# A fused perceiver block: the order of the K/V chunks, the split of the experts' first weights, and the banks of the last expert

## What was changed

The chunks of sequences 1 and 2 are projected at step 11 where step 17 was used before; for sequence 3 the steps stay. The split of w1 is made in four pieces of two experts each, all of them later in half a's tail: two pieces after the second normalisation of the attention, one after the third save of the transposed tokens, one after the addition ahead of the GLU's output. `save_po(3, 1)` comes one stage earlier in VectorE's order. The last expert's outputs go to banks 7 (first sequence) and 6 (second), with a signal of their own for each sequence, and TensorE doesn't wait for `expert_used` ahead of them. Each sequence's result is stored by a DMA of its own.

```diff
-        PREPARE = (1, 3, 5, 7, 9, 13, 15, 17, 19, NT - 3, NT - 2, NT - 1)
+        LAST = (NT - 3, NT - 2, NT - 1)
+        PREPARE = {1: (1, 3, 5, 7, 9, 11, 13, 15, 19, *LAST), 2: (1, 3, 5, 7, 9, 11, 13, 15, 19, *LAST),
+                   3: (1, 3, 5, 7, 9, 13, 15, 17, 19, *LAST)}
...
-        BESIDE_PE, SHIFT_DVE, SAVE_DVE, BESIDE_DVE = len(TAIL_PE), 9, 10, 23
+        BESIDE_PE, SHIFT_DVE, SAVE_DVE, BESIDE_DVE = len(TAIL_PE), 9, 10, 22
...
+        def expert_bank(e, b):
+            return HID_BANKS[3 - b] if e == E - 1 else OUT
...
             for a in range(2):
-                sp.wait_ge(expert_used[a], E)
-                sp.dma_start(out_d[:, HB * a:HB * a + HB, :], y1[:, HB * a:HB * a + HB, :]).then_inc(stored, 16)
-            sp.wait_ge(stored, 32)
+                for b in range(HB):
+                    sp.wait_ge(expert_used[a], E + b)
+                    sp.dma_start(out_d[:, HB * a + b, :], y1[:, HB * a + b, :]).then_inc(stored, 16)
+            sp.wait_ge(stored, B * 16)
...
                         if a == 1 and e < 2 and c == 0:
-                            act.wait_ge(expert_out[0], E)
+                            act.wait_ge(expert_out[0], E + 1)
...
+                def split_w1(first, n):
+                    of_experts = slice(first, first + n)
+                    dve.wait_ge(in_w1, 16)
+                    link(dve.tensor_copy(w1hi[:, of_experts, :], w1[:, of_experts, :]))
+                    dve.tensor_tensor(w1lo[:, of_experts, :], w1[:, of_experts, :],
+                                      w1hi[:, of_experts, :].bitcast(F32), ALU.subtract).then_inc(w1_split, n)
...
                 yield
-                if a == 0:
-                    dve.wait_ge(in_w1, 16)
-                    link(dve.tensor_copy(w1hi[:, :, :], w1[:, :, :]))
-                    dve.tensor_tensor(w1lo[:, :, :], w1[:, :, :], w1hi[:, :, :].bitcast(F32),
-                                      ALU.subtract).then_inc(w1_split, 1)
                 save_attention(0)
                 yield
                 save_attention(1)
                 yield
                 normalise(a, 1)
+                if a == 0:
+                    split_w1(0, 2)
+                    split_w1(2, 2)
                 yield
...
                 save_T(a, 2, "w_ffn")
+                if a == 0:
+                    split_w1(4, 2)
                 yield
...
                 link(dve.tensor_tensor(xa, xa, ya, ALU.add))
+                if a == 0:
+                    split_w1(6, 2)
                 yield
...
-                    dve.wait_ge(expert_out[a], e + 1)
                     for b in range(HB):
-                        s_ = HB * a + b
-                        last = dve.scalar_tensor_tensor(out=y1[:, s_, :], in0=ps[:, OUT, bass.ts(b, D)],
+                        s_, out = HB * a + b, expert_bank(e, b)
+                        dve.wait_ge(expert_out[a], e + 1 + (b if e == E - 1 else 0))
+                        last = dve.scalar_tensor_tensor(out=y1[:, s_, :], in0=ps[:, out, bass.ts(b, D)],
                                                         scalar=gates[:, s_, e:e + 1], in1=y1[:, s_, :],
                                                         op0=ALU.mult, op1=ALU.add)
-                    last.then_inc(expert_used[a], 1)
+                        if b == HB - 1 or e == E - 1:
+                            last.then_inc(expert_used[a], 1)
...
                         elif a == 1:
                             pe.wait_ge(hid_ready[0], FC * (E - 1) + c + 1)
+                            if c == 2:
+                                pe.wait_ge(expert_used[0], E + 1)
...
-                pe.wait_ge(w1_split, 1)
+                pe.wait_ge(w1_split, E)
...
                     pe.wait_ge(hid_ready[a], FC * e + FC)
-                    if e >= 1:
+                    if 1 <= e < E - 1:
                         pe.wait_ge(expert_used[a], e)
-                    elif a == 1:
-                        pe.wait_ge(expert_used[0], E)
                     for b in range(HB):
                         for c in range(FC):
-                            last = mm(ps[:, OUT, bass.ts(b, D)], hid[:, e % 2, c, bass.ts(b, T)], w2[:, e, c, :],
+                            last = mm(ps[:, expert_bank(e, b), bass.ts(b, D)], hid[:, e % 2, c, bass.ts(b, T)], w2[:, e, c, :],
                                       start=(c == 0), stop=(c == FC - 1))
-                        if b == HB - 1:
+                        if b == HB - 1 or e == E - 1:
                             last.then_inc(expert_out[a], 1)
```

More of the change, by code:

```diff
@@ L1387, in ahead @@
             def ahead(m, b_next):
-                c, par = PREPARE.index(m), b_next % 2
+                c, par = PREPARE[b_next].index(m), b_next % 2
                 if c == 0:
@@ L1414, in _ @@
                         scores(b, b % 2, m + 3)
-                    if b + 1 < B and m in PREPARE:
+                    if b + 1 < B and m in PREPARE[b + 1]:
                         ahead(m, b + 1)
```

## What the kernel has to compute

```python
x = x + cross_attention(layernorm(x), ctx)      # 16 heads of 8, 2048 keys
h = layernorm(x)
h = h + min_gru(rmsnorm(h))                     # sigmoid/tanh gates, a scan over the tokens
h = h + causal_attention(rmsnorm(h))            # 16 heads of 8, one window of 128
h = h + glu_ffn(rmsnorm(h))                     # 512 wide, silu(gate) * up
x = x + h
z = layernorm(x)
g = softmax(z @ Wr); w, idx = top_k(g, 2); w = w / w.sum()
x = x + sum_k w[k] * (relu(z @ W1[idx[k]]) @ W2[idx[k]])   # 8 experts, 512 wide
```

## Where the time went without the edit

| | |
|---|---|
| time, median of 3 runs | 290.09 us (288.91 to 291.67) |
| the profiled execution's own time | 286.1 us |
| its span in the profile | 284.1 us |
| TensorE matmul busy | 257.2 us, 91% |
| TensorE weight load busy (overlaps the matmuls) | 194.1 us, 68% |
| ScalarE busy | 174.6 us, 61% |
| VectorE busy | 123.4 us, 43% |
| GpSimd busy | 41.0 us, 14% |
| granted TensorE clock, mean | 0.988 |

### One profiled run, no edit

The page is one execution under the profiler, slowest core; times in us unless marked ns, Lnnn a source line. Parts: engine busy times, 40 slices in busy tenths (PEclk is TensorE's granted clock), DMA queues, the critical chain, the costliest instruction groups (busy, mean ns, idle before and its releaser), DMA issues.

```text
span 284.1 us, 8258 instructions
## 1 busy us (share of the span) xinstructions
PE 257.2 (91%) x3555; PEld 194.1 (68%) x3555; DVE 123.4 (43%) x343; ACT 174.6 (61%) x248; POOL 41.0 (14%) x70
## 2 busy tenths in 40 slices
PE   7888999989999989999998499997898899979994
PEld 2455865765678668668675367776798558969994
DVE  5796255203722003783337402343776315673211
ACT  6467567896686985767988288775343453305550
POOL 5511002312000030010012730000101340000000
PEclk9999899999999999999999799999999999999999
DMA  7369984997089300009979000000000000000000
GB/s 210 83 107 206 253 185 145 164 203 196 2 157 206 87 2 2 2 3 188 209 230 411 12 2 2 2 2 2 0 1 2 1 2 2 0 18 2 0 2 18
DMA packets 4653, 23.63 MB, mean 83 GB/s; under 512 B 1315, under 2 KB 1924, under 8 KB 2500
## 3 DMA queue, kind: packets, MB, share of 16 engines
q1 hardware_dynamic: 4212, 22.83, 33.8%
q10 hardware_dynamic: 402, 0.23, 0.3%
HBM read 9.17 MB, written 0.26 MB: 33 GB/s over the span
## 4 chain that ended last, share of the span: by engine, by line
PE 69%; ACT 9%; DVE 9%; issue 6%; POOL 4%; DMA 1%; DVEq 0%; ACTq 0%; POOLq 0%
PE ps L1113 17%; PE ps L1099 13%; PE ps L1379 9%; ACT probs L533 8%; PE ps L1050 6%; PE ps L1043 5%; PE ps L1326 3%; POOL e_a L487 3%; PE ps L1357 2%; PE ps L1285 2%; PE ps L1358 2%; PE ps L1359 2%; PE ps L1333 1%; PE ps L1298 1%; DVE y L999 1%
## 5 line engine op out<-in xcount | busy, mean ns | idle before, releaser
L533 ACT ACTIVATE probs<-ps 128x1024 f32<-128x1024 f32 x128 | 122.9, 1025 | 41.8 <-PE ps L1099 41.8
L1113 PE MATMUL ps<-probs,vx 128*9 128x128 f32 x2048 | 69.5, 278 | 1.0 <-ACT probs L533 1.0
L1113 PEld LDWEIGHTS ps<-probs,vx 128*9 128x9 f32 x2048 | 50.8, 92 | 17.3 <-issue 7.0
L1099 PE MATMUL ps<-qx,kx 64*128 64x256 f32 x512 | 54.2, 318 | 6.9 <-ACT probs L533 6.9
L1099 PEld LDWEIGHTS ps<-qx,kx 64*128 64x128 f32 x512 | 36.5, 189 | 26.0 <-ACT probs L533 17.2
L1379 PE MATMUL ps<-w,hid 128*128 128x128 f32 x256 | 32.6, 277 | 2.3 <-DVE y L999 2.2
L588 ACT ACTIVATE hid<-ps 128x256 f32<-128x256 f32 x64 | 22.7, 384 | 18.9 <-PE ps L1359 18.9
L1379 PEld LDWEIGHTS ps<-w,hid 128*128 128x128 f32 x256 | 30.4, 192 | 4.0 <-issue 3.9
L1357 PE MATMUL ps<-tThi,w1hi 128*128 128x256 f32 x64 | 19.7, 307 | 1.0 <-ACT hid L588 0.4
L999 DVE SCALAR_TENSOR_TENSOR y<-ps,gates,y 128x128 f32<-128x128 f32 x32 | 9.7, 346 | 24.1 <-PE ps L1379 24.1
L694 DVE COPY vx<-ps 128x512 f32<-128x512 f32 x12 | 8.3, 692 | 26.2 <-PE ps L1050 26.2
(11 more groups left out here) (223 smaller groups left out, 272.6 us busy)
## 6 DMA issues: line engine op xcount, KB each, us to landing
kx<-khi SPq DMA_DIRECT2D x32, 256.0 KB, 5.2
kx<-klo SPq DMA_DIRECT2D x16, 256.0 KB, 5.2
w<-in_w SPq DMA_DIRECT2D x2, 2048.0 KB, 10.7
ctxT<-in_ctx SPq DMA_DIRECT2D x3, 768.0 KB, 8.1
kx<-kx SPq DMA_DIRECT2D x1, 1024.0 KB, 10.4
wa<-in_wa SPq DMA_DIRECT2D x1, 960.0 KB, 9.7
ctxT<-in_ctx SPq DMA_DIRECT2D x2, 384.0 KB, 5.4
xb<-in_x SPq DMA_DIRECT2D x1, 256.0 KB, 3.2
```

The lines of the kernel that those rows point to most:

```text
L533: nc.scalar.activation(probs[:, m % NBUF_P, :].rearrange("p (a n) -> p a n", a=2), score_buf(m), ACT.Exp).then_inc(probs_ready, 1)
L1099: last = mm(ps[:, 2 * (m % 2) + half, bass.ts(n, PT)], kx[rows, par, g, k:k + P], qx[rows, par, g, 0:PT], start=True, stop=True)
L1113: last = mm(ps[32 * i:32 * i + VW, PO + par, bass.ts(g, T)], vx[:, par, 2 * t + n, GH * g + i, :], probs[:, m % NBUF_P, bass.ts(i // 2 * 4 ...
```

## Expected

TensorE, busy 91% of the span, was taken as the bound, so only its idle time could go: 3.6 + 0.9 + 1.1 + 0.2 + 0.7 = 6.5 us, giving 283.6, or 283.8 us with ScalarE waits; range 281.6 to 286.8.

## On the chip

Run time went down by 3.3%.

The changed kernel takes 279.35 us (median of 6 executions, 277.39 to 280.08). The kernel before, run beside it, takes 288.98 us (median of 6, 285.99 to 291.67). The ratio is 0.967, 95% interval 0.9606 to 0.9734: faster by some 9.6 us. The ratios leave out the executions that are over 1.5% above the shortest of their kernel, while the medians are over all; for the 13 executions of the kernel before beside the first four experiments the median without those is 289.25 us instead of 290.23, and for the four with the split put back 282.86 instead of 283.43.

The account below looks back on a forecast made before the run.

Parts of the forecast that it names:

- The forecast's cause: Before the first causal values: w1's split on VectorE and GpSimd's mask hinder each other, mask 4.81 instead of 0.63 us.
- the stall was priced as idle time alone, 3.6 us: Before the first causal values: only TensorE's idle time can go, and removing its wait for the mask saves 3.6 us.
- The pieces of the split fit into VectorE's gaps: Before L929: the first two pieces, 3.5 us, just fit VectorE's idle 4.30 us; later ones are half as long.
- The danger named: Half a's tail: pieces overrun VectorE's gaps, delaying attention output, norm and GLU; about 291 us; slower by over 1%: 0.03.
- The save of po_sb one stage earlier, 0.9 us: Ahead of the normalisation of t: about 0.9 us of TensorE's 1.83 us wait for the save goes.
- The last expert with banks of its own, 1.1 us at the end and 0.2 us in half a: Last expert: no output bank wait, 0.86 us; one sequence's addition left, 0.25 us; half a's mostly hidden wait, 0.2 us.
- The K and V chunks at step 11 instead of 17, 0.7 us by two waits merged into one: Chunks: closing their hole merges two 0.41 us TensorE waits for the exponentials; 0.35 us for each of two sequences.

Follow-up runs that it names:

- the first four experiments: Follow-up runs timed beside 13 executions of the kernel before; among them the split of w1 moved alone in that kernel, 281.45 us against 290.23 us.

## Review

### Why the prediction was right in its direction and too small

**The main cause.** The largest part of the gain comes from the stall that the split of w1 caused: with the split moved alone the kernel took 281.45 us against 290.23 us (ratio 0.969), and with it left where it was but cut in four it took 281.97 us (0.972). In the traces that is 4.4 of the 7.0 us. In the medians the shares overlap: with all else changed and the split put back the kernel took 283.43 us (0.977), so the gains of the parts add up to more than the whole. One VectorE subtraction over 4096 columns ran 4.73 us, a GpSimd mask of 0.63 us that fell into it took 4.81 us, and TensorE stood idle 3.59 us for that mask. Pieces of a quarter hold the mask back to 1.6 us at most, and TensorE no longer waits. The forecast's cause, that the two engines get in each other's way, was right. The runs sharpen it: it is the length of one VectorE instruction that counts, and not the place of the work.

This agrees with the Trainium skill, "SBUF — State Buffer", section "Who interferes with whom": VectorE and GpSimd share a pair of SBUF ports as "an exclusive lock", which an instruction holds to its end, and a VectorE instruction with two SBUF inputs contends with a GpSimd one that reads SBUF. The mask that took 4.81 us ended at 160.28 us, 0.5 us after the subtraction did (155.05 + 4.73 = 159.78 us). That is about the 0.63 us that a mask takes alone, as such a lock would have it.

**The step that failed: the stall was priced as idle time alone, 3.6 us.** The forecast held that only TensorE's idle time can go, since no arithmetic is moved off it; yet its busy time fell from 257.2 to 255.1 us. The stall's second cost is the clock. Behind the stall the granted clock was 0.5 of full speed, 1.2 instead of 2.4 GHz, from about 160.4 to 163.8 us, and 32 value matmuls took 1.93 us instead of 1.06. This stood in the profile of before, in the 7 in the row of the clock (the 8 is the stretch from 27 to 31 us) and in the timeline next to the stall, and was not read:

```profile
PEclk9999899999999999999999799999999999999999
160.73 1.93 PE L1113 MATMUL ps<-probs,vx 128*9 128x128 f32 x32
```

With 3.4 us of extra matmuls put into the stall (the kernel then took 286.43 us, ratio 0.9899), the mask and the place where TensorE gets on stayed the same, the clock stayed at 1.00, and the stretch was 1.5 us shorter. In the profiled execution the stretch gained 4.0 us in all: 3.6 of idleness, about 1.5 of clock, less a wait of 0.99 us that came up once the stall was gone. That 4.0 lies so near the forecast's 3.6 is luck: the clock and the new wait, both missing from the sum, nearly cancel. What the new wait is for, the traces don't show.

The Trainium skill, "TensorE: Matmul & The Clock Gate", Part 1, tells the same of the mechanism: the throttled state is the default and activity releases it. At the stall the trace agrees: the clock fell once TensorE had been idle for 3.59 us, and did not fall when that time was filled. It is not the only place: the same trace has half rate from about 27 to 31 us while TensorE is working, behind shorter waits of 0.94 and 0.42 us, and the changed kernel has it from about 26 to 30 us.

**What the one profile could not show: other executions spend longer at half rate.** In a second profile of the unchanged kernel (span 289.6 us) the clock stayed at half rate from 160 to 170 us and was there again from 204 to 211 us, which makes 4.9 of the 5.5 us between its two profiles. Thirteen further executions of the unchanged kernel had mean clocks of 0.953 to 0.981 and took 286.76 to 293.65 us; those of the changed kernel had 0.988 to 0.994 and took 277.39 to 280.08 us. At the same mean clock of 0.988 the spans are 284.1 and 277.9 to 278.2 us. So about 6 us of the gain are there at equal mean clock, near the 6.5 us that the forecast summed, and the other 3 to 4 us go with the higher clock. That these are half-rate stretches like the ones in the second profile is argued from the mean clocks: only two executions of the unchanged kernel have a trace. The forecast took a sum from a profile whose execution took 286.1 us and subtracted it from a median of 290.09 us; much of those 4 us between the two is what the change removes.

**The pieces of the split fit into VectorE's gaps: right.** VectorE's idle time ahead of half a's attention output went from 4.30 to 0.44 us, and from there to half b's first transpose VectorE's stages came 4.2 us earlier, as the attention output did, and the one behind the moved save of po_sb 4.0 us. The danger named, about 291 us by delayed stages, did not come.

**The save of po_sb one stage earlier, 0.9 us: right.** TensorE's wait for it went from 1.83 to 0.91 us. That it also spares some executions the second half-rate stretch is not shown: that stretch lies behind this wait, but the save was not run by itself. It would be one reason why the kernel with the split put back and all else changed is 6 to 7 us under before by its median, where its trace explains 3.3.

**The last expert with banks of its own, 1.1 us at the end and 0.2 us in half a: slightly low.** The experts at the end gained 1.4 us and the smaller store 0.2 us; the stretch with half a's last expert gained 0.2 us, as forecast.

**The K and V chunks at step 11 instead of 17, 0.7 us by two waits merged into one: too high, and not by that mechanism.** The wait moved, it did not close: 0.41 us at 43.71 us turned up as 0.42 us at 51.97 us, and a later one of 0.38 us went. What is left is 0.5 us in the stretch from sequence 2's bound to sequence 3's, 42.06 against 41.56 us, the same in the marks of both orders. In the two profiles compared the stretch ahead of it is 0.3 us longer after, with a wait of 1.45 us at the change of sequence instead of 0.64, but that is not shown to be the new order's doing, for the unchanged kernel's second profile has 1.14 us there:

```profile
63.45 1.06 PE L1113 MATMUL ps<-probs,vx 128*9 128x128 f32 x32 [0.64 <-ACT probs L533]
```

```profile
63.83 1.06 PE L1113 MATMUL ps<-probs,vx 128*9 128x128 f32 x32 [1.14 <-ACT probs L533]
```

This rests on traces; the chunks alone were not run.

### What to carry to other kernels

A long VectorE instruction with two SBUF inputs beside a short GpSimd instruction on the critical path is a stall: cut it into pieces before looking for a better place. Price a stall of TensorE at its idle time plus what the matmuls behind it take at half rate, and look at the granted clock next to it. Where a kernel's median lies well over its profiled execution, ask first how often its clock falls, since a change that removes an idle stretch can gain more in the median than in the one profile.

### What the runs showed of the hardware that had not been expected

Adding 6.5 us of useless matmuls in and behind a stall of 3.6 us did not make the kernel measurably slower (ratio 0.9964, 0.9917 to 1.0011), and its times spread over 3.4 us (ten executions) instead of 6.9 us (thirteen). The same program and the same stall left the clock at half rate until about 163.8 us in one execution and until 170 us in another. The clock was also at half rate from about 27 to 31 us, in a stretch in which TensorE never paused. The GpSimd mask and the VectorE pieces took turns instruction by instruction: mask 0.63 to 1.61 us, copy 0.69 to 1.12 us, subtraction 1.23 to 1.47 us.
